# Graph layers on one core: three of ten gathers per group of edge layer 1 become early fetches of raw x rows

## The edit

Of the ten tiles of groups 1 to 38, tiles 4, 8 and 9 are no longer gathered from `g_table` in edge layer 1. Their rows of raw x are fetched earlier into `x_rows` (114 tiles in SBUF): 40 during the count, 6 before the node stage, 6 after each batch of coefficients but the last there, the rest at its end. In edge layer 1 VectorE computes their layernorm coefficients and ScalarE normalises them into `got`; the factor dis[dst] is looked up by one 391-column matmul per tile against `dis_all` and a masked sum, and multiplied into the edge's weight. The ring of x groups shrinks from 16 to 12 and that of outputs from 8 to 4; coefficients are made for four groups at a time instead of two, with statistics up to 7 groups ahead instead of 4. The splitting of the bias b2e moves from the count to the end of the node stage.

```diff
-RING = 16
-OUT_RING = 8
+RING = 12
+OUT_RING = 4
+BATCH = 4
-AHEAD = {1: 4}
+AHEAD = 7
+X_AT = (4, 8, 9)
+X_RUNS = ((4, 0, 1), (8, 1, 2))
+XT = len(X_AT)
+X_TILES = (NG - 1) * XT
+X_EARLY, X_LATE, X_BATCH = 40, 6, 6
...
+                at = X_EARLY + X_LATE
+                for g in range(0, NG, BATCH):
+                    many, b = min(BATCH, NG - g), g % RING
+                    pool.wait_ge(x_rows_in, 16 * min(at, X_TILES))
+                    self.coefficients(nc.gpsimd, pool_steps, g, b, b // BATCH, many, K, P, "both" if g else "shift")
+                    if g + BATCH < NG:
+                        fetch_x_rows(pool, at, X_BATCH)
+                        at += X_BATCH
+                self.coefficients(nc.gpsimd, pool_steps, NG, NG % RING, RING // BATCH - 1, 1, 1, TAIL)
+                fetch_x_rows(pool, at, X_TILES)
...
+        def fetch_x_rows(pool, at, many):
+
+            for which in range(at, min(at + many, X_TILES)):
+                col = (1 + which // XT) * K + X_AT[which % XT]
+                pool.indirect_dma_start(x_rows[:, which, :], None, x[:, :],
+                                        bass.IndirectOffsetOnAxis(dst_i[:, col:col + 1], axis=0)
+                                        ).then_inc(x_rows_in, 16)
...
-                for b in range(0, AHEAD[1], 2):
-                    nodes_1.coefficients(nc.gpsimd, pool_steps, b, b, b // 2, 2, K, P, "scale")
+                pool.wait_ge(edges_in, 16 * 6)
+                fetch_x_rows(pool, 0, X_EARLY)
+                pool.wait_ge(x_rows_in, 16 * X_EARLY)
+                nodes_1.coefficients(nc.gpsimd, pool_steps, 0, 0, 0, BATCH, K, P, "scale")
+                fetch_x_rows(pool, X_EARLY, X_LATE)
...
+                        if with_x(g):
+                            sp.wait_ge(x_hot_ready, g)
+                            sp.sem_inc(waited, 1)
+                            for m, j in enumerate(X_AT):
+                                sp.dma_start(x_spread[:, b, m * P:(m + 1) * P],
+                                             dst_by_tile[bass.ds(g * (K * P) + j * P, P)].partition_broadcast(P)
+                                             ).then_inc(x_spread_in[b], 16)
...
-                        for j in js:
+                        for j in fetched(g, js):
                             pool.indirect_dma_start(got[0:n, b, j, :], None, g_table[:, :],
...
+                            for j, m, many in X_RUNS:
+                                held = weight[:, b, j:j + many]
+                                steps.link(nc.vector.tensor_tensor(held, held, x_dis[:, b, m:m + many], ALU.mult))
...
+                    def x_edges(h, i, b):
+
+                        dve.wait_ge(x_spread_in[b], i * (16 * XT) + (16 * XT if b else 0))
+                        nodes = x_spread[:, b, :]
+                        steps.link(nc.vector.tensor_scalar(x_main[:, :], nodes, first_node[:, :], None, ALU.is_ge))
+                        steps.link(nc.vector.scalar_tensor_tensor(out=x_main[:, :], in0=nodes, scalar=end_node[:, :],
+                                                                  in1=x_main[:, :], op0=ALU.is_lt, op1=ALU.mult))
+                        nc.vector.scalar_tensor_tensor(out=x_hot[:, :], in0=nodes, scalar=tail_node[:, :],
+                                                       in1=x_main[:, :], op0=ALU.is_equal, op1=ALU.add
+                                                       ).then_inc(x_hot_ready, 1)
+                        for m in range(XT):
+                            last = nc.vector.bn_stats(x_st[:, m, :], x_rows[:, bass.ds(x_tile(h, m), 1), :].rearrange(
+                                "p o d -> p (o d)"))
+                        steps.link(last)
+                        dve.wait_ge(x_normed, h)
+                        layernorm_coefficients(nc.vector, steps, P, XT, None, None, x_st, x_small,
+                                               x_scale[:, b, :], x_shift[:, b, :]).then_inc(x_coef_ready, 1)
+                        dve.wait_ge(x_looked_up, h)
+                        for m in range(XT):
+                            last = nc.vector.scalar_tensor_tensor(
+                                out=x_dis_terms[:, m, :], in0=iota_r[:, :], scalar=x_r[:, bass.ds(h, 1), m],
+                                in1=dis_p[m][:, 0:T + 1], op0=ALU.is_equal, op1=ALU.mult,
+                                accum_out=x_dis[:, b, m:m + 1])
+                        steps.link(last)
+                        dve.sem_inc(x_dis_ready, 1)
...
+                        if with_x(g + 2):
+                            x_edges(g + 2, i + 1, b)
...
+                    x_positions()
                     edges(0, 0, 0, K, P)
+                    dve.wait_ge(x_rows_in, 16 * X_TILES)
+                    x_edges(1, 0, 1)
...
+                    def x_norm(h, b):
+                        act.wait_ge(x_coef_ready, h)
+                        for m, j in enumerate(X_AT):
+                            last = nc.scalar.activation(
+                                got[:, b, j, :], x_rows[:, bass.ds(x_tile(h, m), 1), :].rearrange("p o d -> p (o d)"),
+                                ACT.Relu, scale=x_scale[:, b, m:m + 1], bias=x_shift[:, b, m:m + 1])
+                        last.then_inc(x_normed, 1)
...
+                            if with_x(g):
+                                pe.wait_ge(x_normed, g + 2)
...
+                        if with_x(g + 2):
+                            look_up(g + 2)
+
+                    def look_up(h):
+                        pe.wait_ge(x_hot_ready, h + 2)
+                        pe.wait_ge(x_dis_ready, h)
+                        for m in range(XT):
+                            last = nc.tensor.matmul(dis_p[m][:, 0:T + 1], x_hot[:, m * P:(m + 1) * P], dis_all[:, :],
+                                                    start=True, stop=True)
+                        last.then_inc(x_looked_up, 1)
```

More of the change, by code:

```diff
@@ L33 @@
 PAIRS = K // 2
-RING = 16
-OUT_RING = 8
+RING = 12
+OUT_RING = 4
+SUMS_RING = 8
+BATCH = 4
 ACT_K = 2
@@ L48 @@
 assert RING % OUT_RING == 0 and OUT_RING % 2 == 0 and NG % 2 == 1 and 2 < NG % RING < RING
-assert max(AHEAD.values()) <= RING - 2 and DEEP % RING == 0 and DEEP < NG
+assert AHEAD <= RING - 2 and RING % BATCH == 0 and DEEP % SUMS_RING == 0 and DEEP < NG
 class Steps:
@@ L103, in build @@
         zeros = sb("zeros", [P, K * D])
+        iota_r = sb("iota_r", [P, T + 1], F16)
+        first_node, end_node, tail_node = (sb(n, [P, 1]) for n in ("first_node", "end_node", "tail_node"))
         w1e, w2e, w1n, w2n = sb("w1e", [DE, D]), sb("w2e", [D, D]), sb("w1n", [D, D]), sb("w2n", [D, D])
@@ L164, in size, with node_groups @@
             return K, P
[L166 to L170, removed]
+        def node_groups(eng, group):
+            turns = NG // RING - 1
+            with eng.Fori(0, turns) as i:
                 for b in range(RING):
                     group(i * RING + b, i, b, K, P)
[L173 to L176, removed]
+            for g in range(turns * RING, NG + 1):
+                group(g, g // RING, g % RING, *size(g))
         class LayernormNodes:
@@ L190, in __init__ @@
                 self.st, self.coef = buf("st", [P, RING * K, 6]), buf("coef", [P, 2, RING * K])
-                self.small = buf("small", [P, RING // 2 + 1, 4, 2 * K])
+                self.small = buf("small", [P, RING // BATCH, 4, BATCH * K])
                 self.rows_in = [flag(f"rows_in{b}") for b in range(RING)]
@@ L224, in coefficients, with pool_program @@
                                     ).then_inc(self.coef_ready, many)
-            def pool_program(self, pool, stage, then=None, then_steps=0):
+            def pool_program(self, pool):
                 pool_steps.eng = pool
[L231 to L250, removed]
+                at = X_EARLY + X_LATE
[8 more added lines that the diff above has]
+                fetch_x_rows(pool, at, X_TILES)
         def node_group_ahead(g, i, b, m):
@@ L261, in node_rows, with x_tile @@
             return rows(table)[:, bass.ds(g * K, K), :]
+        x_rows_stack = ctx.enter_context(ExitStack())
+        x_rows = x_rows_stack.enter_context(nc.sbuf_tensor("x_rows", [P, X_TILES, D], F32))
+        x_rows_in = sem("x_rows_in")
+        def x_tile(h, m):
+            return (h - 1) * XT + m
+        def fetch_x_rows(pool, at, many):
[4 more added lines that the diff above has]
+                                        ).then_inc(x_rows_in, 16)
         nodes_1_stack = ctx.enter_context(ExitStack())
-        nodes_1 = LayernormNodes(nodes_1_stack, "_n1", x, None, dis_all, AHEAD[1])
+        nodes_1 = LayernormNodes(nodes_1_stack, "_n1", x, None, dis_all, AHEAD)
         stored = [sem(f"stored{b}") for b in range(OUT_RING)]
@@ L278, in build @@
             q_short = ph.enter_context(nc.sbuf_tensor("q_short", [P, T + 1], F16))
-            iota_r = ph.enter_context(nc.sbuf_tensor("iota_r", [P, T + 1], F16))
             q = ph.enter_context(nc.sbuf_tensor("q", [P, T + 1], F32))
```

(113 more changed lines are left out.)

2 lines of the change are left out of this document (1 added, 1 removed).

## The program it belongs to

```python
h = relu(layernorm(x))
deg = segment_sum(ones, src); dis = where(deg > 0, deg ** -0.5, 0)
w = where(src == dst, 0, dis[src] * edge_weight * dis[dst])
x = x + segment_sum(w[:, None] * h[dst], src) + (dis * dis)[:, None] * h
h = relu(layernorm(x))
messages = h[src] * (silu(edge_features @ We1 + be1) @ We2 + be2)
agg = segment_sum(messages, dst)
x = x + h + silu(agg @ Wn1 + bn1) @ Wn2 + bn2
```

## Where the time went without the edit

| what | value |
|---|---|
| median of 3 runs (lowest, highest) | 3126.55 us (3119.2, 3130.41) |
| profiled execution: its time, its span | 3138.19 us, 3136.4 us |
| GpSimd (POOL) busy | 2315.5 us, 74% |
| VectorE (DVE) busy | 1478.1 us, 47% |
| TensorE (PE) busy | 1467.5 us, 47% |
| ScalarE (ACT) busy | 935.2 us, 30% |
| DMA packets, bytes, mean rate | 245,663, 388.76 MB, 124 GB/s |

### Its profile

One profiled execution on the slowest core, in us unless ns is written; L12 is line 12 of the kernel. 1 busy time (PEld: TensorE's weight loads), 2 busy tenths in 40 slices (PEclk: granted clock), 3 DMA queues, 4 the chain that ended last, 5 costly groups with the idle time before them and its releaser, 6 DMA issues. The chain is left out here.

```text
span 3136.4 us, 34573 instructions
## 1 busy us (share of the span) xinstructions
PE 1467.5 (47%) x6841; PEld 1226.1 (39%) x6841; DVE 1478.1 (47%) x6223; ACT 935.2 (30%) x2327; POOL 2315.5 (74%) x2273
## 2 busy tenths in 40 slices
PE   5400233333333333333327566555666565666397
PEld 3200233333333333333325454443444444544296
DVE  9999432424233232423325445554544554555154
ACT  7688100000000000000014433443443343343264
POOL 1266688888888888888867777777777777777596
PEclk9855566666666666666656665767656656566699
DMA  3098544444444444444435444555545555555399
GB/s 151 24 412 355 154 83 83 83 80 79 82 83 83 83 83 83 75 81 83 67 78 120 98 100 99 118 98 102 116 96 104 106 109 105 106 110 109 63 416 395
DMA packets 245663, 388.76 MB, mean 124 GB/s; under 512 B 38604, under 2 KB 175080, under 8 KB 245608
## 3 DMA queue, kind: packets, MB, share of 16 engines
q0 software_dynamic: 137600, 104.17, 26.1%
q1 hardware_dynamic: 108008, 284.04, 25.6%
HBM read 206.85 MB, written 170.72 MB: 120 GB/s over the span
## 5 line engine op out<-in xcount | busy, mean ns | idle before, releaser
L745 PE MATMUL head_p<-got,same 128*128 128x128 f32 x2186 | 428.4, 384 | 1023.2 <-DMA got<-g_table,gather_at 800.2
L745 PEld LDWEIGHTS head_p<-got,same 128*128 128x128 f32 x2186 | 413.3, 295 | 1038.0 <-issue 967.6
L914 POOL DMA_INDIRECT m_table<-sums,sums_at x391 | 628.6, 1608 | 211.8 <-issue 159.0
L640 POOL DMA_INDIRECT z_table<-sums,sums_at x391 | 623.3, 1594 | 127.9 <-issue 118.3
L623 POOL DMA_INDIRECT got<-g_table,gather_at x391 | 399.1, 1021 | 119.2 <-issue 112.2
L893 POOL DMA_INDIRECT got<-z_table,gather_at x391 | 391.7, 1002 | 120.4 <-issue 118.9
L723 ACT ACTIVATE sums<-head_p 128x512 f32<-128x512 f32 (+1 forms) x79 | 46.9, 593 | 1198.4 <-PE rest_p L745 1193.9
L654 DVE COPY gather_at<-dst_i 128x10 int32 (+2 forms) x40 | 6.9, 174 | 789.7 <-DMA got<-g_table,gather_at 784.3
L1137 PE MATMUL pair_sums<-same,message 128*128 128x256 f32 x390 | 205.2, 623 | 360.0 <-DVE message L999 360.0
L1146 PE MATMUL weighed_p<-w1n,turned_sums 128*128 128x128 f32 (+1 forms) x782 | 198.0, 400 | 141.7 <-ACT turned_sums L1076 140.5
L1137 PEld LDWEIGHTS pair_sums<-same,message 128*128 128x128 f32 x390 | 83.9, 268 | 457.7 <-issue 418.9
(11 more groups left out here) (136 smaller groups left out, 2761.0 us busy)
## 6 DMA issues: line engine op xcount, KB each, us to landing
z_table<-zt SPq DMA_DIRECT2D x39, 660.0 KB, 9.7
zr<-z_table SPq DMA_DIRECT2D x39, 660.0 KB, 6.9
rows_n<-in_x SPq DMA_DIRECT2D x39, 640.0 KB, 9.1
g_table<-gt SPq DMA_DIRECT2D x39, 640.0 KB, 6.6
spread<-in_src_by_tile SPq DMA_DIRECT2D x78, 320.0 KB, 3.8
m_table<-zeros SPq DMA_DIRECT2D x78, 320.0 KB, 4.2
spread<-in_dst_by_tile SPq DMA_DIRECT2D x195, 128.0 KB, 3.0
mn<-m_table SPq DMA_DIRECT2D x39, 640.0 KB, 12.2
```

The lines of the kernel that those rows point to most:

```text
L640: pool.indirect_dma_start(z_table[:, :], bass.IndirectOffsetOnAxis(sums_at[0:n, b, j:j + 1], axis=0), sums[0:n, b, j, :], None, compute_op ...
L745: last = nc.tensor.matmul(to, same[0:n, b, k, at:at + n], got[0:n, b, unit[later], :], start=(later == m), stop=(later == len(unit) - 1))
L914: pool.indirect_dma_start(m_table[:, :], bass.IndirectOffsetOnAxis(sums_at[0:n, b, j:j + 1], axis=0), sums[0:n, b, j, :], None, compute_op ...
```

## A guess before measuring

GpSimd's issue of row transfers was taken to set the pace in edge layer 1. Terms -151 + 20 + 35 + 8 = -88 us gave 3038 us, range 2985 to 3100; chance of faster 0.86.

## Timing with the edit

Run time went down by 0.69%.

The changed kernel takes 3111.22 us (median of 11 runs, 3102.54 to 3119.7); the kernel before, run beside it, 3137.18 us (11 runs, 3119.2 to 3147.56). The ratio is 0.9931 with a 95% interval of 0.9914 to 0.9947: faster by 0.7%, some 22 us by that ratio and 26 us by the medians, a quarter to a third of the 88 us forecast. The profiled execution took 3106.64 us (span 3104.9 us).

The account below looks back on a forecast made before the run.

Parts of the forecast that it names:

- -151 + 20 + 8 = -123: Edge layer 1: -151 us for gathers removed, 20 us taken back for waits and slower issue, 8 us for start preparation.
- Three gathers fewer in 38 groups: Edge layer 1, GpSimd's chain: 114 gathers at 1.33 us each go, -151 us, leaving 28.5 us a group.
- new waits and slower issue: Edge layer 1: 20 us taken back for tight look-up, scatter landings and slower GpSimd issue beside a busier VectorE.
- forecast 9: Edge layer 1, VectorE: an estimated 9 us more a group for compares, coefficient chain and PSUM reads.
- The layer's start: Start of edge layer 1: preparation there costs about 8 us.
- The node stage, +35 us from DMA work: Node stage: grows some 35 us from early fetches beside a DMA 87% busy, smaller output ring included.
- 42 + 6.5 us: Node stage DMA: 74 early fetches at about 0.57 us make 42 us; four groups fewer loaded ahead, 6.5 us.
- The way to be slower that was named: Node-stage coefficients held up by GpSimd's fetch waits (+80 us), layer 1's group at 31 us (+95 us): about 3160 us; slower 0.10.

## Looking back

### Why the prediction was wrong

The main cause of the miss: **VectorE's loop of edge layer 2, a stage that the change doesn't touch, was moved in the instruction stream by the code ahead of it and was fetched anew in each of 17 turns; that layer took 1423 us instead of 1360 to 1380.** Twelve idle VectorE instructions ahead of that loop took the changed kernel from 3111 to 3070 us; 45 such in the kernel before took it from 3135 to 3186 us, with the same pauses and the same 1422 us in that layer, where 218 changed nothing (0.9989). By the count of VectorE's instructions the loop of 267 paused where it started at the places 247 and 252 of a block of 256, so that it reached a third block, and did not at 202, 164 and, twelve behind 247, at 3 of the next. The Trainium skill's page "Runtime: NRT & Kernel Launch", section "Instruction fetch mechanics", tells of such blocks of 256 instructions, two of them held; these five places agree with it. The forecast gave a later stage with the same code no term at all; that is the step that failed.

What the pauses cost is best read from all the profiles, since a stage varies between profiles of the same code while the totals agree to 0.3% (in us; the lengths are from one layer's first zero write to the next, and to the last stage's first load):

| kernel | node stage ends | edge layer 1 | edge layer 2 |
|---|---|---|---|
| before | 333.5 | 1277.0 | 1360.4 |
| before, smaller rings | 332.6 | 1261.9 | 1371.7 |
| before, 218 idle instructions | 333.7 | 1262.0 | 1379.6 |
| before, 45 idle instructions | 333.9 | 1262.6 | 1422.3, pauses |
| changed | 378.6 | 1137.9 | 1423.3, pauses |
| changed, 5 idle instructions | 379.9 | 1137.2 | 1433.0, pauses |
| changed, 12 idle instructions | 391.2 | 1136.4 | 1377.1 |

Between pairs that differ by idle instructions alone the pauses cost 43 to 62 us, by the means of both kinds 54 us. Layer 1 in the profile of the kernel before is 15 us longer than in three others with the same code for that layer, for a reason that stays open: the gathers' issue took 1021 ns there and 988 or 989 ns in the others, as here with the smaller rings:

```profile
L624 POOL DMA_INDIRECT got<-g_table,gather_at x391 | 386.6, 989 | 119.2 <-issue 113.4
```

With the three, layer 1 became 125 us shorter where the forecast had -151 + 20 + 8 = -123; the node stage became 45 us longer instead of 35; and 54 us of pauses had no term. Together that is -26 us, as the medians have it, and without the pauses -80 us against the -88 forecast.

How 6 us pauses reach the end: between 1700 and 2860 us of the changed kernel VectorE stood still 93.5 us at the loop's start and 31.3 us at a second stop nine instructions on. It makes the messages that TensorE sums and GpSimd scatters, so GpSimd, which sets the pace there, waits longer. Its waits by line in edge layer 2, first before, then after:

```profile
POOL m_table L914 <- issue: 159.0, 356, 5.8
...
POOL m_table L914 <- ACT sums L1081: 33.3, 27, 4.1
POOL m_table L914 <- DMA m_table<-sums,sums_at: 19.5, 8, 3.4
```

```profile
POOL m_table L1045 <- DMA m_table<-sums,sums_at: 121.3, 50, 5.1
...
POOL m_table L1045 <- issue: 102.0, 313, 2.9
POOL m_table L1045 <- ACT sums L1212: 50.0, 28, 5.6
```

Together 211.8 and 273.3 us; the sum is 212 to 232 us in the four profiles without the pauses and 273 to 283 us in the three with them. Half or more of VectorE's 125 us does not reach the end. How the rest is split between late sums and late landings stays open: in the kernel before with 45 idle instructions, equally slow, the landings had 23.8 us and "issue" 191.4 us, and with the smaller rings alone, without pauses, the landings had 76.6 us. So the names of these waits are not to be trusted one by one, and only their sum is.

The other steps, with what was measured:

- Three gathers fewer in 38 groups, -151 us, less 20 us for new waits and slower issue, -131 us: right. Layer 1 without its start took 1108 to 1110 us in the three profiles of the changed layer and 1242 to 1243 us in three of the old one, -133 us; the profile of the kernel before alone, with 1257.7 us, would give -148. The slower issue that the deduction allowed for is some 13 us of it: 277 gathers at 1035 ns instead of 988. VectorE took 7.9 us more a group (714.0 less 413.7 us over 38; forecast 9), and TensorE's look-up fitted between the groups. Behind three gathers the wait for the scatter's landing was 4.0 us in all, and the wait for ScalarE's sums 14.7 us, once, at the start.
- The layer's start, +8 us: 28.3 us from its first instruction to the first scatter instead of 19.3, +9: right.
- The node stage, +35 us from DMA work: +45.1 us. The last z store is issued 28.7 us later, and a tail of fetches behind the last coefficients, which had no term of its own, is 16 us. The DMA's busy time in the stage grew by an estimated 27 us (86% of 193.5 us before, 81% of 238.6 us after), less than the 42 + 6.5 us that the forecast reckoned for fetches and rings; the smaller rings alone cost nothing. How much of the 28.7 us is DMA work and how much GpSimd's waits for its own fetches no run separates.
- The way to be slower that was named, coefficients held up by GpSimd's waits for its own fetches and a group of 31 us: those waits were 44.7 us over nine batches, and layer 1's group took 28.5 us on average (1109.6 over 39).

### What to carry to other kernels

A change in one stage moves every later instruction of an engine; as here, a loop longer than one block of 256 instructions can then fall over one block more and pay a fetch at each turn, in a stage that nobody touched. So compare stage by stage what should be equal, and look at the time from a loop's branch to its next instruction and at the packets of the instruction queue. Where they show it, a few idle instructions ahead of the loop are a remedy and a test of the diagnosis: twelve brought 41 us here, more than the change without them. And compare a stage in more than one profile: one and the same layer 1 took 1262 or 1277 us in kernels whose totals agreed to 0.3%.

### What the runs showed that was not expected

An engine's time depends on where its loop starts: of two builds that differ by seven idle instructions, the one pauses 4.7 to 7.5 us a turn, the other 0.3 us.

GpSimd's issue of an indirect fetch is slow beside the count's one-hot compares on VectorE: 2.35 us each, against 0.95 us in the node stage. Its timeline in the changed kernel:

```profile
37.99 2.35 POOL L269 DMA_INDIRECT x_rows<-in_x,dst_i  x1 [0.30 <-issue]
40.65 2.35 POOL L269 DMA_INDIRECT x_rows<-in_x,dst_i  x1 [0.30 <-issue]
```

With twelve idle instructions added, in the profiled execution, one of them took 56.76 us, until the count was nearly over:

```profile
64.70 56.76 POOL L269 DMA_INDIRECT x_rows<-in_x,dst_i  x1 [0.30 <-issue]
121.77 0.95 POOL L269 DMA_INDIRECT x_rows<-in_x,dst_i  x1 [0.30 <-issue]
```

The fetches then outlasted the count, and the last step of the node stage's first coefficients began at 162.5 us instead of 148.7, about as much later as that run's node stage ended. Whether other executions have this, no run here shows. The Trainium skill, page "SBUF — State Buffer", section "Who interferes with whom", says that VectorE in certain modes and GpSimd lock each other out of a shared pair of ports, for a whole instruction. The 2.35 us an issue agree with that, but no run here took the compares away to show it.
